# Statistics of a second half of channels in parts of loads, with epsilon inside the root

## What was changed

The second half of the channels is dealt out in blocks of 512 pixels, nine for each engine as before. VectorE takes load 1, one block of load 3, load 4 and two blocks of load 5; ScalarE takes loads 0 and 2, two blocks of load 3 and one of load 5, in eight calls where there were six. ScalarE's first call, an Identity pass over load 0, stands ahead of the first root. The root reads the group variance straight from PSUM, with epsilon as its bias. The Newton correction has two three-operand steps in place of three others, and VectorE's sum with epsilon, which the correction needs, stands behind the wait for the root. Two of the four filler products ahead of the second `group_sums` are gone.

```diff
-DVE_LOADS = (0, 4, 5)
-ACT_LOADS = (1, 2, 3)
+DVE_PARTS = ((1, 0, 3), (3, 2, 1), (4, 0, 3), (5, 0, 2))
+ACT_PARTS = ((0, 0, 3), (2, 0, 3), (3, 0, 2), (5, 2, 1))
...
+            pool.memset(eps[:, :], EPS).then_inc(s_eps, 1)
...
             def std(n, lo, hi):
-                act.wait_ge(s_var, n)
-                act.activation(gn_t[:, 4, lo:hi], gn_t[:, 3, lo:hi], ACT.Sqrt).then_inc(s_std, 1)
+                act.wait_ge(s_gps, 2 * n)
+                act.activation(gn_t[:, 4, lo:hi], small_ps[:, 8 * n - 4:8 * n - 4 + hi - lo], ACT.Sqrt, bias=eps[:, :]
+                               ).then_inc(s_std, 1)
...
-            def shifted_sums():
-                act.wait_ge(s_shift, 1)
-                for n, i in enumerate(ACT_LOADS):
-                    act.wait_ge(s_x[1][i], 16)
-                    for k, func in enumerate((ACT.Identity, ACT.Square)):
-                        act.activation(value[:, k, n * LOADW:(n + 1) * LOADW], xn[:, 1, i * LOADW:(i + 1) * LOADW],
-                                       func, bias=shift[:, :], accum_out=sums_x[:, k, n:n + 1]).then_inc(s_sums, 1)
+            def shifted_sums(n, k):
+                i, at, blocks = ACT_PARTS[n]
+                act.wait_ge(s_x[1][i], 16)
+                part = slice(i * LOADW + at * CHUNK, i * LOADW + (at + blocks) * CHUNK)
+                act.activation(value[:, k, n * LOADW:n * LOADW + blocks * CHUNK], xn[:, 1, part],
+                               (ACT.Identity, ACT.Square)[k], bias=shift[:, :], accum_out=sums_x[:, k, n:n + 1]
+                               ).then_inc(s_sums, 1)
...
             act.activation(ident_h[:, :], ident, ACT.Copy).then_inc(s_ident, 1)
+            act.wait_ge(s_eps, 1)
+            act.wait_ge(s_shift, 1)
+            shifted_sums(0, 0)
             std(1, 0, 1)
-            shifted_sums()
+            shifted_sums(0, 1)
+            for n in range(1, len(ACT_PARTS)):
+                for k in range(2):
+                    shifted_sums(n, k)
             std(2, 1, 2)
...
-            keep_clock(4)
+            keep_clock(2)
             group_sums(1, 1, 2)
             keep_clock(4)
...
                 dve.wait_ge(s_gps, 2 * n + 2)
-                dve.tensor_scalar(row[3], small_ps[:, 8 * n + 4:8 * n + 4 + w], EPS, None, ALU.add
-                                  ).then_inc(s_var, 1)
-
                 dve.wait_ge(s_std, n + 1)
-                dve.wait_ge(s_var, n + 1)
+                mark(dve.tensor_scalar(row[3], small_ps[:, 8 * n + 4:8 * n + 4 + w], EPS, None, ALU.add))
                 step(dve.reciprocal(row[5], row[4]))
-                step(dve.tensor_tensor(row[6], row[5], row[5], ALU.mult))
-                step(dve.tensor_tensor(row[6], row[6], row[3], ALU.mult))
-                step(dve.tensor_scalar(row[6], row[6], -0.5, 1.5, ALU.mult, ALU.add))
-                step(dve.tensor_tensor(rstd[:, layer, lo:hi], row[5], row[6], ALU.mult))
+                step(dve.tensor_tensor(row[6], row[5], row[3], ALU.mult))
+                step(dve.scalar_tensor_tensor(row[6], row[6], -0.5, row[5], ALU.mult, ALU.mult))
+                step(dve.scalar_tensor_tensor(rstd[:, layer, lo:hi], row[6], 1.5, row[5], ALU.add, ALU.mult))
...
             def act_stats():
-                dve.wait_ge(s_sums, 2 * len(ACT_LOADS))
-                step(dve.tensor_scalar(sums_x[:, 2], sums_x[:, 0], 1.0 / LOADW, None, ALU.mult))
+                dve.wait_ge(s_sums, 2 * len(ACT_PARTS))
+                step(dve.tensor_tensor(sums_x[:, 2], sums_x[:, 0], sums_x[:, 3], ALU.mult))
...
             group_norm(0, 0, 0, 1)
             dve.wait_ge(s_shift, 1)
-            load_stats(1, DVE_LOADS[0], 0)
-            extreme(0, 0, 0)
-            for k, i in enumerate(DVE_LOADS[1:]):
-                ins = load_stats(1, i, (k + 1) * (LOADW // CHUNK))
+            at = 0
+            for n, (i, first, blocks) in enumerate(DVE_PARTS):
+                ins = load_stats(1, i, at, first, blocks)
+                at += blocks
+                if n == 0:
+                    extreme(0, 0, 0)
             step(ins)
             act_stats()
-            group_norm(0, 1, 1, 2, act_at + len(ACT_LOADS))
+            group_norm(0, 1, 1, 2, act_at + len(ACT_PARTS))
```

More of the change, by code:

```diff
@@ L284, in build @@
         sample = fb("sample", [P, 6])
-        sums_x = fb("sums_x", [P, 3, len(ACT_LOADS)])
+        sums_x = fb("sums_x", [P, 4, len(ACT_PARTS)])
+        eps = fb("eps", [P, 1])
         mv = fb("mv", [P, HALVES, 2])
@@ L333, in build @@
         s_gin = sem("group_in")
-        s_var = sem("variance_ready")
         s_std = sem("std_ready")
+        s_eps = sem("eps_ready")
         s_norm = sem("norm_ready")
@@ L640, in _ @@
             act.wait_ge(s_bias, 16 * 4)
-            act.wait_ge(s_sums, 2 * len(ACT_LOADS))
+            act.wait_ge(s_sums, 2 * len(ACT_PARTS))
             act.wait_ge(s_vmean, 1)
@@ L1091, in sample_shift, with load_stats @@
                 dve.tensor_scalar(shift[:, :], sample[:, 1:2], -1.0, None, ALU.mult).then_inc(s_shift, 1)
-            def load_stats(a, i, at):
+            def load_stats(a, i, at, first=0, blocks=LOADW // CHUNK):
                 dve.wait_ge(s_x[a][i], 16)
-                for j in range(LOADW // CHUNK):
-                    ins = dve.bn_stats(stats[:, a, at + j],
-                                       xn[:, a, i * LOADW + j * CHUNK:i * LOADW + (j + 1) * CHUNK])
+                for j in range(blocks):
+                    begin = i * LOADW + (first + j) * CHUNK
+                    ins = dve.bn_stats(stats[:, a, at + j], xn[:, a, begin:begin + CHUNK])
                 return ins
             tuples = stats[:, 1].rearrange("p c (h s) -> p (c h) s", s=3)
-            act_at = 2 * len(DVE_LOADS) * (LOADW // CHUNK)
-            act_tuples = tuples[:, act_at:act_at + len(ACT_LOADS)]
+            act_at = 2 * sum(blocks for _, _, blocks in DVE_PARTS)
+            act_tuples = tuples[:, act_at:act_at + len(ACT_PARTS)]
             def act_stats():
-                dve.wait_ge(s_sums, 2 * len(ACT_LOADS))
-                step(dve.tensor_scalar(sums_x[:, 2], sums_x[:, 0], 1.0 / LOADW, None, ALU.mult))
+                dve.wait_ge(s_sums, 2 * len(ACT_PARTS))
+                step(dve.tensor_tensor(sums_x[:, 2], sums_x[:, 0], sums_x[:, 3], ALU.mult))
                 mark(dve.tensor_scalar(act_tuples[:, :, 1], sums_x[:, 2], shift[:, :], None, ALU.subtract))
@@ L1149, in copy_tiles @@
                 dve.tensor_scalar(qT[:, c % 2], qT_ps[:, c % 2], -F16_BASE, None, ALU.add).then_inc(s_qT, 1)
-            mark(dve.memset(act_tuples[:, :, 0], float(LOADW)))
+            for n, (_, _, blocks) in enumerate(ACT_PARTS):
+                mark(dve.memset(act_tuples[:, n:n + 1, 0], float(blocks * CHUNK)))
+                mark(dve.memset(sums_x[:, 3, n:n + 1], 1.0 / (blocks * CHUNK)))
             for i in range(LOADS):
```

## The computation

```python
def _gn(v, G=32, eps=1e-5):
    B_, C_, H_, W_ = v.shape
    g = v.reshape(B_, G, C_ // G, H_, W_)
    m = jnp.mean(g, axis=(2, 3, 4), keepdims=True)
    s = jnp.var(g, axis=(2, 3, 4), keepdims=True)
    return ((g - m) / jnp.sqrt(s + eps)).reshape(v.shape)

x = x + _L0_conv_ref(_gn(x), Wq, bq, Wk, bk, Wv, bv)   # quantised spectrum, mask, value product
x = x + _L1_conv_ref(_gn(x), weight_matrix)            # 3x3 convolution
```

## Baseline

| | before |
|---|---|
| median of 3 runs | 463.92 us (463.44 to 464.19) |
| profiled execution, own time | 463.89 us |
| its span in the trace | 462.1 us |
| TensorE products (PE) | 415.7 us busy, 90% of the span |
| VectorE (DVE) | 401.3 us, 87% |
| ScalarE (ACT) | 225.3 us, 49% |
| GpSimd (POOL) | 127.0 us, 27% |

### Profiler output for the unedited kernel

One profiled execution on the slowest core, in us unless ns is written; L12 is line 12 of the kernel. 1 busy time (PEld: TensorE's weight loads), 2 busy tenths in 40 slices (PEclk: granted clock), 3 DMA queues, 4 the chain that ended last, 5 costly groups with the idle time before them and its releaser, 6 DMA issues.

```text
span 462.1 us, 6156 instructions
## 1 busy us (share of the span) xinstructions
PE 415.7 (90%) x2150; PEld 352.9 (76%) x2150; DVE 401.3 (87%) x661; ACT 225.3 (49%) x318; POOL 127.0 (27%) x160
## 2 busy tenths in 40 slices
PE   0299999998999999996189999999999999999996
PEld 0154444775777777774089999999999999999996
DVE  5879997982678999998786999999999998999785
ACT  1454776975788888886035134413421521422210
POOL 1125300003468998989620043000000000000000
PEclk9999999999999999999569999999999999999999
DMA  8970300125249888989110010000060000060016
GB/s 329 414 289 0 77 1 1 35 70 142 64 70 174 167 147 166 170 147 188 27 35 0 1 34 1 1 1 1 1 272 2 0 1 0 1 255 19 0 52 221
DMA packets 16543, 41.35 MB, mean 89 GB/s; under 512 B 2435, under 2 KB 11014, under 8 KB 15878
## 3 DMA queue, kind: packets, MB, share of 16 engines
q0 software_dynamic: 8400, 15.34, 17.8%
q1 hardware_dynamic: 8118, 25.68, 14.6%
HBM read 31.58 MB, written 9.44 MB: 89 GB/s over the span
## 4 chain that ended last, share of the span: by engine, by line
PE 58%; DVE 16%; ACT 10%; issue 6%; DMA 5%; POOL 2%; SPq 1%; DVEq 1%; ACTq 0%; POOLq 0%
PE psum L1009 34%; PE psum L858 10%; PE psum L1020 5%; DVE scratch L1194 3%; DMA xn<-x 3%; ACT scratch L678 2%; DMA table_ring<-inverse 2%; PE psum L835 2%; ACT scratch L672 2%; DVE value L1354 2%; PE psum L823 2%; ACT psum L669 2%; PE psum L843 2%; DVE stats L1228 1%; DVE value L1220 1%
## 5 line engine op out<-in xcount | busy, mean ns | idle before, releaser
L1009 PE MATMUL psum<-v_ring,u_w 128*128 128x384 f32 x1044 | 190.2, 342 | 1.0 <-DVE odd_b L1373 0.6
L1009 PEld LDWEIGHTS psum<-v_ring,u_w 128*128 128x128 f32 x1044 | 187.6, 188 | 2.1 <-DVE v_ring L1349 1.2
L770 ACT ACTIVATE v_ring<-v_buf 128x768 fp32r<-128x768 f32 x41 | 34.7, 846 | 103.0 <-PE psum L1009 49.1
L935 PE MATMUL psum<-wq_sb,scratch 128*128 128x256 f32 x288 | 72.8, 383 | 0.4 <-ACT scratch L678 0.4
L935 PEld LDWEIGHTS psum<-wq_sb,scratch 128*128 128x128 f32 x288 | 49.4, 190 | 12.7 <-ACT scratch L678 1.3
L858 PE MATMUL psum<-xn,scratch 128*128 128x512 f32 x104 | 48.2, 625 | 2.1 <-DVE scratch L1081 2.1
L1349 DVE TENSOR_TENSOR v_ring<-v_buf,v_ring 128x768 fp32r<-128x768 f32 x41 | 40.2, 981 | 2.9 <-ACT v_ring L770 2.8
L858 PEld LDWEIGHTS psum<-xn,scratch 128*128 128x128 f32 x104 | 20.6, 201 | 27.7 <-issue 25.2
L1114 DVE TENSOR_REDUCE ext<-scratch 128x1 f32<-128x1536 f32 x24 | 40.1, 1743 | 0.0
L1194 DVE TENSOR_TENSOR scratch<-scratch,psum 128x768 f32<-128x768 f32 x24 | 22.8, 951 | 17.7 <-ACT scratch L672 13.1
L475 POOL DMA_DIRECT2D table_ring<-inverse x24 | 20.3, 847 | 63.8 <-PE psum L924 63.5
(11 more groups left out here) (138 smaller groups left out, 665.4 us busy)
## 6 DMA issues: line engine op xcount, KB each, us to landing
xn<-x SPq DMA_DIRECT2D x12, 768.0 KB, 12.1
value<-x POOLq DMA_DIRECT2D x21, 384.0 KB, 5.5
table_ring<-inverse POOLq DMA_DIRECT2D x24, 288.0 KB, 5.4
out<-value SPq DMA_DIRECT2D x2, 3072.0 KB, 8.8
region_w<-wconv SPq DMA_DIRECT2D x6, 384.0 KB, 3.1
region_w<-forward SPq DMA_DIRECT2D x1, 1728.0 KB, 19.7
out<-value SPq DMA_DIRECT2D x1, 1536.0 KB, 5.2
scratch<-x SPq DMA_DIRECT2D x3, 384.0 KB, 4.8
```

What stands on the lines that cost most here:

```text
L770: act.activation(split_part(r, 0), transformed(r), ACT.Copy).then_inc(s_hi, 1)
L935: pe.matmul(query_ps[:, d], fq[:, j, a, d * P:(d + 1) * P], wq_sb[:, a, :], start=a == 0, stop=False)
L1009: last = pe.matmul(bank(r, m), u_w[:, n, p, wl, m * P:(m + 1) * P], v_ring[:, r % VS, vl, :, n // 3, n % 3:n % 3 + W], start=n == 0 and j ...
```

## A guess before measuring

Between 18 and 35 us VectorE, ScalarE and TensorE wait for each other over two group norms, and the second releases VectorE's extrema. Fillers 0.6 later, less 0.2 and 0.1 saved, gave +0.3 us: 464.2, range 463.0 to 465.2.

## Timing with the edit

The kernel needs nearly the same time, 0.20% more.

| | before | changed |
|---|---|---|
| median of 22 runs | 463.77 us (463.12 to 464.19) | 464.18 us (463.60 to 467.02) |
| ratio, with its interval | | 1.0020 (1.0012 to 1.0029) |
| profiled execution, own time and span | 463.89, 462.1 us | 467.02, 465.0 us |
| TensorE products, VectorE, ScalarE busy | 415.7, 401.3, 225.3 us | 416.6, 400.5, 226.1 us |

The median moved by 0.4 us, the mean by more, for the changed kernel's executions fall into levels: 12 of 22 at 463.6 to 464.2, 9 at 465.2 to 465.9, and one at 467.0, which is the profiled one. The kernel before has one level.

A forecast was written before the change was run, and what follows sets the result against it.

The forecast's parts named there:

- "same": Whole kernel: time about unchanged, chance 0.58, beside faster at 0.22 and slower at 0.20.
- The load stays with the root: First norm: table load of 1.28 us follows the Identity pass; root starts near 21.35, 1.6 later, value products 1.5 later.
- The correction gives back 0.1 us at each norm: Both norms: one operation of 0.2 less, a read of the sum moved behind the root; about 0.1 us saved each.
- The other saving, 0.19 us for the sum with epsilon: Second norm: the add of epsilon ahead of the root goes off the path, saving 0.19 us.
- The fillers end at 31.9: Second norm: halved filler products start near 31.05 and end at 31.9, 0.6 us later than before.
- the aggregate of the second half's statistics at 31.4: Second norm: ScalarE's sums start with the first load, so shared statistics end at 31.4, before the fillers.
- the 0.6 us of delay: Second norm: the filler products' end moves from 31.30 to 31.9, 0.6 us later.
- the sum of +0.3: Second norm: 0.6 later fillers, less 0.2 for epsilon and 0.1 for the correction, gives +0.3 us.
- A shift at VectorE's extrema reaches the end: After the second norm: extrema run on without gaps, so a shift there reaches the kernel's end almost whole.
- the sharing gives nothing back: Second norm, strongest way to slower: aggregate keeps the 1.5 and ends at 32.06; with 0.3 saved, 465.1 us. Slower: 0.20.

## Review

### Why the prediction came out right, and where its steps were off

The prediction was 464.2 us, range 463.0 to 465.2, with "same" the likeliest at 0.58; measured were 464.18 us in the median and a ratio of 1.0020 (1.0012 to 1.0029). The main cause of the outcome is that a gain of about 1 us was eaten up by a table load. ScalarE's load of 1.28 us moved onto the path of the first norm and delayed TensorE's value products by 1.41 us. With an unused root as ScalarE's first operation, which takes the load off the path, and all four filler products left in, the kernel took 462.21 us, where the kernel before took 463.23 on the same chip. With the load in its new place and nothing else changed it took 464.17. Taking the two fillers out brought nothing: 464.50 us without and 464.71 with them on another chip, 463.22 beside 463.23 in the kernel before, and a loss with the early load, 463.02 against 462.21. What the shorter filler work gives back is lost again, since without the two fillers about half of the executions take 1.2 us or more longer than the rest; in all three profiles of such executions TensorE's clock fell to half, for 3 to 7 us.

That the median hit 464.2 is in part luck. The executions fall into levels, 12 of 22 at 463.60 to 464.19 and ten at 465.22 to 467.02, which the prediction did not foresee. The median lies at the upper edge of the lower level; with two more executions in the upper ones it would have been over 465.2, past the end of the range.

- **The load stays with the root.** Right. The load was foreseen between the Identity pass and the root, and the root near 21.35; it started at 21.13. The value products were to come 1.5 us later and came 1.41 later. The trace of before shows one load ahead of the copy and another ahead of the first root, and that order holds after the change. The Trainium skill, page "ScalarE: Activation LUTs", section "Table sets: the hidden batching unit", says that cheap functions such as identity are in every set; the trace agrees, as the Identity pass at 18.15 ran ahead of the second load. The Trainium skill, same page, section "What ACT_TABLE_LOAD costs", puts a switch to another set at about 1283 ns for the load and about 1380 ns more for a drain. The trace agrees with the load, 1.28 us, and shows no drain: the root started 0.02 us behind it.
- **The correction gives back 0.1 us at each norm.** Not so. From the root's start to the first value product it took 1.62 us, and 1.61 before; in the second layer the correction gave 0.01. At the second norm the stretch from the root's start to the scaled weights did fall, from 1.45 to 1.22 us, but there VectorE had stood for 0.28 us ahead of the reciprocal with nothing to wait for, and no longer does. The other saving, 0.19 us for the sum with epsilon that no longer stands ahead of the root, was right: 0.19 in the second profile of the changed kernel.
- **The fillers end at 31.9, the aggregate of the second half's statistics at 31.4.** Both early. The aggregate ended at 31.06 and 31.02 in the two profiles of the changed kernel, so the shared statistics gave back most of the delay. The fillers ended at 30.45 and 30.93, since the 12 records of the first value products do not have one length: 8.22 us in the trace of before, which the sum took for granted, and 6.84 to 8.15 in the others. So TensorE waited for the aggregate, not for the fillers, and the 0.6 us of delay that the sum of +0.3 starts from was not there: the first group sum ended 0.06 us later than before in the second profile (31.48, before 31.42). In its place stands a term that the prediction did not have. VectorE stood for 0.46 us, before 0.04, between that sum and its read of the mean, waiting for nothing that the profile shows. With 0.42 us saved from the second group sum to the scaled weights, the extrema started 0.04 us late; in the first profile, where the clock was already half, 0.28.
- **The saving in the second layer was left out.** The same norm code runs again there: from the aggregate to the first convolution product it took 5.35 or 5.36 us in all six traces with the change and 5.92 in the two without. Only 0.20 of the 0.57 us come from the root that reads PSUM; 0.36 are the wait of VectorE ahead of the mean, which is shorter there by about as much as it is longer in the first layer. Why it moves is not shown.
- **A shift at VectorE's extrema reaches the end.** It does where the clock holds: with four fillers in the changed kernel the extrema came 0.17 and 1.33 us late in two profiles, and ScalarE's pass over x that follows the value products (the level pass) 0.18 and 1.33. Where the clock falls, the path is TensorE's: with extrema 0.28 and 0.04 us late, the level pass of the changed kernel came 3.24 and 1.64 late.
- **The slower side was named wrongly.** The prediction's way to a slower kernel was that the sharing gives nothing back, at 465.1 us. That price does not follow from its own steps: an aggregate that ends at 32.06 is 0.76 us behind the fillers' end of before, 31.30, and not 1.5, which with 0.3 saved makes 464.4. What goes with the slow executions is TensorE's clock. In the first profile TensorE was idle for 0.67 and 1.19 us around the first group sum and was granted 0.50 afterwards; in the second, idle for 0.15 and 1.19 us, it was granted 0.61 and 0.92 in the next two stretches. The profiles stand for the two upper levels, near 465.5 (nine of 22) and at 467.0 (one). That two fillers do this by themselves is shown by the kernel before with only those two taken away: four of its 11 executions lay at 464.03 to 464.69, over the seven at 462.54 to 463.27, and its trace has the clock at 0.73 and 0.65 after gaps of 1.29 and 0.78 us.
- **Why four fillers are no remedy with the late load.** Put back in the changed kernel, they took these levels away, and the clock was 1.00 in both profiles; but they start up to 1.3 us later than in the kernel before and then end up to 1.6 us behind the aggregate (32.64 against 31.06), and the kernel took 1.0021 and 1.0022 of before.

Open: the executions of the changed kernel whose clock held should lie below the kernel before by the traces (at most 0.28 us late at the extrema, 0.57 saved later), yet the lower level lies 0.2 us above it in both batches. No profile of such an execution was taken, and the one profile of before has the longest first products of all (8.22 us), so its other executions may reach the extrema earlier than 34.59; this is argued, not shown. Open too is why the early load gained 1.96 us in the median, when the value products came 1.60 us earlier and the level pass of the profiled executions 0.83.

### What to carry to other kernels

Before an operation of ScalarE is put ahead of another, look where the table load stands in the trace: a load that is hidden in a wait comes into the open when something is put in front of its function, and one unused call of that function at the start hides it again (1.96 us in the median here, for a call of 0.20 us). Filler products are not idle work to be cut by their own length: measure what TensorE does in the gap that they leave, over a dozen runs rather than in one trace, since the clock may fall in some executions only. Where a helper serves two stages, cost the change in both, and read in the trace after which wait shrank before the edit is given the credit: most of the saving in the second layer was a wait of VectorE that no edit was aimed at.

### What the runs showed of the hardware

Short gaps were enough. TensorE idle for 0.67 us, a group sum, then 1.19 us idle, brought the granted clock to 0.50. In another execution of the same kernel the first gap was only 0.15 us and the clock still fell, for about half as long. With four fillers there was no first gap, the second of 1.19 us was still there, and the clock held in three profiles. It also held in the one profile with an early load and two fillers, whose fillers ended just behind the aggregate, so that the first gap was missing there as well. It differs between executions of one kernel: by their times about half of those with two fillers show it, in lengths that cost 0.8, 1.6 and 3.2 us at the level pass in the three profiles.

VectorE stood for up to 0.46 us between a group sum of TensorE and its own next operation, with nothing to wait for in the profile, and the change moved that wait though the operations around it stayed as they were: 0.46 us in the first layer's second norm and 0.04 in the second layer in all six traces with the changed program, 0.04 and 0.41 in the two with the old one.

The first value products after the quiet start run at half rate for a time that differs between executions, although the granted clock reads 1.00 there (from 22.7 to 29.4 in the kernel before). Why is not shown. Weight loads of the kernel before, 0.86 us apart, then 0.43:

```profile
25.77 0.34 PEld L858 LDWEIGHTS psum<-xn,scratch 128*128 128x128 f32 x1 [0.52 <-issue]
26.63 0.34 PEld L858 LDWEIGHTS psum<-xn,scratch 128*128 128x128 f32 x1 [0.52 <-issue]
27.26 0.19 PEld L858 LDWEIGHTS psum<-xn,scratch 128*128 128x128 f32 x1 [0.30 <-issue]
27.69 0.19 PEld L858 LDWEIGHTS psum<-xn,scratch 128*128 128x128 f32 x1 [0.24 <-issue]
```

A fall ahead of the convolution (0.50 from 222 to 236 in the kernel before) costs nothing lasting: its first 36 records took 8.23 to 9.40 us, but from the first convolution product to the span's end it was 229.0 to 229.2 us in every kernel whose trace was taken.
